# Another order of the steps in a fused feed-forward, attention and feed-forward block

## What was changed

The text of the order is rewritten; no step is added or taken away, and no step's instructions or waits are edited. In GpSimd's own sequence `half_bias`, which stood between `weight 4` and `weight 5`, now stands behind `norm 2`; `weight 7`, `weight 8` and `mask_rows` stand later, among the steps of `up 1`. In VectorE's sequence `stats 2` and `stats 3` now stand before `up 0 1`, which is where its first low part of the hidden layer is made. In the DMA queue's sequence (SyncE), the second part of chunk 1's keys, `load_keys 1 1`, stood behind the store at `sums 3` and now stands ahead of it; both stand behind `load_queries 1 1` and `max_rows 2`. What these steps wait for:

The diff:

```diff
--- before.py
+++ after.py
@@ -110,33 +110,36 @@
 
 
 ORDER_TEXT = """
-    stats 0-1, norm 0-1, weight 0, transpose 0-1, weight 1-4, up 0 0-2, half_bias, weight 5, stats 2, up 0 3-5,
-    norm 2, up 0 6-7, down 0 0 0, base 0, stats 3, transpose 2, down 0 0 1, weight 6, down 0 1 0, weight 7,
-    down 0 1 1, down 0 2 0-1, stats 4, norm 3, weight 8, norm 4, base 1, down 0 3 0, mask_rows, transpose 3,
-    down 0 3 1, stats 5, transpose 4, norm 5, up 1 0-2, base 2, transpose 5, up 1 3-4, qkv 0 0, parts 0 0, constants,
-    qkv 0 1, up 1 5-7, down 1 0 0, qkv 0 2, parts 0 1-2, qkv 0 3, down 1 0 1, down 1 1 0-1, down 1 2 0-1, parts 0 3,
-    down 1 3 0, stats 6, down 1 3 1, base 3, load_keys 0 0, stats 7, load_queries 0 0-1, norm 6, values 0 0, norm 7,
-    values 0 1, transpose 6-7, load_keys 0 1, maxima 0 0-1, qkv 1 0, parts 1 0, maxima 0 2, qkv 1 1, values 1 0,
-    maxima 0 3, qkv 1 2, parts 1 1, maxima 0 4-5, parts 1 2, qkv 1 3, values 1 1, split_max 0, maxima 1 0, max_rows 0,
-    maxima 1 1-2, parts 1 3, maxima 1 3-5, maxima 2 0, scores 0, maxima 2 1-2, scores 1, maxima 2 3, load_keys 1 0,
-    maxima 2 4-5, sums 0, load_queries 1 0, max_rows 1, maxima 3 0, split_max 1, scores 2, maxima 3 1, scores 3,
-    maxima 3 2, load_queries 1 1, maxima 3 3, sums 1-3, maxima 3 4, max_rows 2, maxima 3 5, scores 4, maxima 4 0-1,
-    scores 5, own_rows 0, load_keys 1 1, maxima 4 2-3, scores 6, sums 4, max_rows 3, maxima 4 4, gather 0,
-    split_max 2-3, scores 7, maxima 4 5-6, scores 8, maxima 4 7-8, split_max 4-5, sums 5-7, maxima 4 9, scores 9,
-    maxima 4 10-11, sums 8, maxima 4 12, scores 10, maxima 4 13, scores 11, maxima 5 0-1, scores 12, maxima 5 2,
-    sums 9-11, maxima 5 3, max_rows 4, scores 13, maxima 5 4, scores 14, maxima 5 5-6, scores 15, maxima 5 7, sums 12,
-    split_max 6, sums 13, maxima 5 8-9, scores 16, maxima 5 10, scores 17, maxima 5 11-12, sums 14-15, maxima 5 13,
-    scores 18-19, maxima 6 0-2, own_rows 1, sums 16-18, max_rows 5, maxima 6 3-4, gather 1, scores 20, maxima 6 5,
-    scores 21, maxima 6 6-7, sums 19, maxima 6 8, scores 22-23, maxima 6 9-11, scores 24, maxima 6 12, sums 20-23,
-    maxima 6 13, scores 25, gather 2, maxima 7 0-1, scores 26, maxima 7 2, sums 24, scores 27, maxima 7 3-4,
-    max_rows 6, scores 28, maxima 7 5, scores 29, attention 0 0, maxima 7 6-8, scores 30, sums 25-29, maxima 7 9,
-    split_max 7, gather 3, maxima 7 10, scores 31-32, maxima 7 11-12, scores 33, maxima 7 13, sums 30-31,
-    scores 34-35, sums 32-33, max_rows 7, scores 36-37, sums 34-35, attention 0 1, gather 4, scores 38, sums 36-37,
-    scores 39-40, project 0, scores 41, sums 38-39, gather 5-6, scores 42, project 1, stats 8, scores 43, sums 40-41,
-    scores 44-45, sums 42-43, norm 8, scores 46, transpose 8, scores 47, sums 44-45, base 8, sums 46-47, up 2 0,
-    attention 1 0, up 2 1-5, attention 1 1, up 2 6-7, down 2 0 0, project 2-3, stats 9, down 2 0 1, down 2 1 0,
-    norm 9, transpose 9, gather 7, store 0, down 2 1 1, up 3 0-7, down 3 0 0-1, down 3 1 0, store 1, down 3 1 1,
-    base 9
+    stats 0-1, norm 0-1, weight 0, transpose 0-1, weight 1-3, stats 2, weight 4, up 0 0, stats 3, weight 5,
+    up 0 1-5, norm 2, up 0 6, half_bias, up 0 7, down 0 0 0, norm 3, transpose 2, down 0 0 1, base 0, weight 6,
+    base 1, down 0 1 0-1, stats 4, norm 4, down 0 2 0, transpose 3, down 0 2 1, down 0 3 0-1, stats 5, norm 5,
+    weight 7, up 1 0, weight 8, up 1 1-3, transpose 4, constants, transpose 5, base 2, up 1 4-5, qkv 0 0,
+    parts 0 0, qkv 0 1, mask_rows, up 1 6, down 1 0 0, up 1 7, base 3, parts 0 1, qkv 0 2, parts 0 2, qkv 0 3,
+    down 1 0 1, down 1 1 0, parts 0 3, load_keys 0 0, down 1 1 1, stats 6, down 1 2 0, load_queries 0 0,
+    down 1 2 1, down 1 3 0-1, stats 7, values 0 0, norm 6, values 0 1, norm 7, load_keys 0 1, transpose 6-7,
+    maxima 0 0-1, load_queries 0 1, qkv 1 0, maxima 0 2, parts 1 0, qkv 1 1-2, values 1 0, maxima 0 3-4,
+    parts 1 1-2, maxima 0 5, qkv 1 3, values 1 1, max_rows 0, maxima 1 0-2, split_max 0, parts 1 3,
+    maxima 1 3-5, maxima 2 0-1, scores 0, load_keys 1 0, maxima 2 2-4, load_queries 1 0, maxima 2 5, sums 0,
+    max_rows 1, split_max 1, scores 1, maxima 3 0, own_rows 0, scores 2, maxima 3 1, load_queries 1 1,
+    maxima 3 2-3, max_rows 2, load_keys 1 1, scores 3, maxima 3 4, split_max 2, maxima 3 5, scores 4,
+    split_max 3, maxima 4 0-2, scores 5, sums 1, maxima 4 3, scores 6, sums 2, maxima 4 4-5, sums 3, scores 7,
+    maxima 4 6, max_rows 3, scores 8, sums 4, maxima 4 7, sums 5, maxima 4 8, split_max 4, sums 6, maxima 4 9,
+    scores 9, maxima 4 10-11, sums 7, maxima 4 12-13, sums 8, scores 10, gather 0, sums 9, maxima 5 0-1,
+    scores 11-12, maxima 5 2, sums 10, split_max 5, max_rows 4, maxima 5 3, scores 13, maxima 5 4-5, sums 11,
+    scores 14-15, maxima 5 6, sums 12, maxima 5 7-8, scores 16, maxima 5 9, sums 13-15, maxima 5 10, scores 17,
+    maxima 5 11, scores 18, maxima 5 12, sums 16, maxima 5 13, scores 19, maxima 6 0, sums 17, maxima 6 1-2,
+    scores 20, maxima 6 3, sums 18, own_rows 1, max_rows 5, scores 21, maxima 6 4, scores 22, maxima 6 5-6,
+    sums 19, maxima 6 7, scores 23, maxima 6 8, sums 20-22, maxima 6 9, scores 24, maxima 6 10-11, sums 23,
+    maxima 6 12, scores 25, maxima 6 13, sums 24, maxima 7 0-1, scores 26, gather 1, maxima 7 2, scores 27,
+    maxima 7 3-4, split_max 6, max_rows 6, scores 28, maxima 7 5, scores 29, maxima 7 6, gather 2-3, sums 25,
+    scores 30, attention 0 0, sums 26, maxima 7 7, sums 27-28, maxima 7 8, scores 31, maxima 7 9, scores 32,
+    split_max 7, maxima 7 10, sums 29, scores 33, maxima 7 11, sums 30-31, maxima 7 12, scores 34, maxima 7 13,
+    scores 35, sums 32, scores 36, sums 33, max_rows 7, scores 37, sums 34-35, attention 0 1, sums 36,
+    scores 38-39, sums 37, scores 40, project 0, scores 41, gather 4, project 1, sums 38-39, scores 42-43,
+    stats 8, sums 40-41, scores 44-45, sums 42, norm 8, transpose 8, scores 46-47, gather 5, sums 43-47,
+    gather 6, up 2 0, attention 1 0, up 2 1, gather 7, up 2 2-3, base 8, up 2 4-5, attention 1 1, store 0,
+    up 2 6-7, down 2 0 0, project 2-3, stats 9, down 2 0 1, norm 9, down 2 1 0, transpose 9, down 2 1 1,
+    up 3 0-7, base 9, down 3 0 0, store 1, down 3 0 1, down 3 1 0-1
 """
```

## What the kernel has to compute

```python
x = x + 0.5 * ffn(layernorm(x), proj1, proj1_bias, proj2, proj2_bias)      # x: (4, 1024, 256) f32, hidden 1024
x = x + attention(layernorm(x), Wq_sem, Wk_sem, Wq_geo, Wk_geo, Wv, Wo)
x = x + 0.5 * ffn(layernorm(x), proj1, proj1_bias, proj2, proj2_bias)

def ffn(x, proj1, b1, proj2, b2):
    h = gelu(x @ proj1.T + b1)                    # exact gelu
    return h @ proj2.T + b2

def attention(x, Wq_sem, Wk_sem, Wq_geo, Wk_geo, Wv, Wo):    # 16 heads
    q = concat([heads(x @ Wq_sem.T), rope(heads(x @ Wq_geo.T))], -1)     # 8 + 8 wide
    k = concat([heads(x @ Wk_sem.T), rope(heads(x @ Wk_geo.T))], -1)
    scores = where(causal, (q @ k.T) / sqrt(16), finfo(float32).min)     # 1024 x 1024 for each head
    return merge(softmax(scores) @ heads(x @ Wv.T)) @ Wo.T
```

## Where the time went without the edit

| | |
|---|---|
| time, median of 3 runs | 191.33 us (191.17 to 192.37) |
| span of the profiled execution, slowest core (core 2) | 190.2 us |
| spans of all cores | 185.5 to 190.2 us |
| granted TensorE clock, core 2 / core 4 (185.5 us) | 0.964 / 0.982 |
| busy on core 2: TensorE, VectorE, ScalarE, GpSimd | 87%, 66%, 52%, 29% |
| chain that ended last: TensorE, VectorE, ScalarE, DMA | 65%, 10%, 6%, 6% |

### One profiled run, no edit

One profiled execution on the slowest core, in us unless ns is written; L12 is line 12 of the kernel. 1 busy time (PEld: TensorE's weight loads), 2 busy tenths in 40 slices (PEclk: granted clock), 3 DMA queues, 4 the chain that ended last, 5 costly groups with the idle time before them and its releaser, 6 DMA issues.

```text
span 190.2 us, 3880 instructions; the slowest of 8 cores (185.5 to 190.2 us)
## 1 busy us (share of the span) xinstructions
PE 166.1 (87%) x1512; PEld 131.7 (69%) x1512; DVE 125.2 (66%) x238; ACT 99.1 (52%) x175; POOL 54.7 (29%) x104
## 2 busy tenths in 40 slices
PE   0489959999999998788999469999999999968993
PEld 0377859987899986565667236656666768967993
DVE  2744783877866465888999545999996046775340
ACT  3458853048584123233766325665869888641840
POOL 1304758962273620251520100010433131004000
PEclk9999996999999999969999957999999999999999
DMA  5996710067022349983478911000100111000101
GB/s 159 185 283 190 273 41 3 0 72 36 3 83 85 103 127 130 176 215 89 118 130 147 153 35 34 15 20 25 60 28 33 29 59 55 31 0 0 55 3 55
DMA packets 15690, 15.87 MB, mean 83 GB/s; under 512 B 1928, under 2 KB 14600, under 8 KB 15672
## 3 DMA queue, kind: packets, MB, share of 16 engines
q1 hardware_dynamic: 14712, 15.13, 32.4%
q0 software_dynamic: 816, 0.49, 3.6%
q10 hardware_dynamic: 144, 0.00, 0.0%
HBM read 12.13 MB, written 3.93 MB: 84 GB/s over the span
## 4 chain that ended last, share of the span: by engine, by line
PE 65%; DVE 10%; ACT 6%; DMA 6%; issue 4%; SPq 4%; POOL 3%; ACTq 0%; DVEq 0%; POOLq 0%
PE ring L749 18%; PE bank L749 12%; PE pv_ps L914 10%; PE bank L895 9%; PE ring L867 9%; DMA hb<-in_b 6%; SPq L407 2%; PE bank L898 2%; ACT g L558 2%; SPq L339 2%; DVE nmax L714 1%; PE ring L871 1%; POOL w L438 1%; DVE xn L643 1%; DVE res L690 1%
## 5 line engine op out<-in xcount | busy, mean ns | idle before, releaser
L599 ACT ACTIVATE behind_h<-bank 128x1024 f32<-128x1024 f32 (+3 forms) x48 | 37.7, 809 | 20.1 <-PE bank L898 14.3
L716 DVE TENSOR_REDUCE pmax<-ring 128x1 f32<-128x512 f32 (+1 forms) x56 | 35.3, 684 | 8.3 <-PE ring L867 6.4
L749 PE MATMUL ring<-xt,w 128*128 128x512 f32 (+1 forms) x192 | 37.2, 352 | 1.5 <-DVE xt L656 1.5
L749 PEld LDWEIGHTS ring<-xt,w 128*128 128x128 f32 x192 | 30.6, 196 | 7.0 <-issue 1.9
L867 PE MATMUL ring<-k_st,q_st 104*128 104x512 bf16 (+1 forms) x96 | 29.4, 358 | 6.3 <-issue 4.1
L661 DVE TENSOR_TENSOR h<-g,h 128x512 fp32r<-128x512 f32 (+1 forms) x32 | 19.2, 612 | 15.2 <-ACT h L548 15.2
L895 PE MATMUL bank<-q_st,k_st 107*128 107x256 bf16 (+3 forms) x192 | 27.1, 251 | 0.0
L749 PE MATMUL bank<-w,h 128*128 128x256 f32 x192 | 25.6, 293 | 0.0
L749 PEld LDWEIGHTS bank<-w,h 128*128 128x128 f32 x192 | 24.8, 199 | 0.5 <-DVE h L661 0.2
L558 ACT ACTIVATE g<-ring,b_sb 128x512 f32<-128x512 f32 (+1 forms) x32 | 18.5, 579 | 6.2 <-PE ring L749 5.1
L895 PEld LDWEIGHTS bank<-q_st,k_st 107*128 107x128 bf16 x192 | 17.4, 100 | 5.9 <-ACT behind_h L599 1.1
(11 more groups left out here) (85 smaller groups left out, 209.0 us busy)
## 6 DMA issues: line engine op xcount, KB each, us to landing
k_parts_d<-k_parts SPq DMA_DIRECT2D x4, 384.0 KB, 2.6
q_st<-q_parts_d SPq DMA_DIRECT2D x12, 96.0 KB, 3.4
k_st<-k_parts_d SPq DMA_DIRECT2D x2, 576.0 KB, 7.6
x<-in_x SPq DMA_DIRECT2D x4, 256.0 KB, 6.3
stage<-in_w1t SPq DMA_DIRECT2D x4, 256.0 KB, 5.6
stage<-in_w2t SPq DMA_DIRECT2D x2, 512.0 KB, 9.7
o_d<-o_sb SPq DMA_DIRECT2D x8, 128.0 KB, 1.7
q_parts_d<-q_parts SPq DMA_DIRECT2D x4, 192.0 KB, 2.5
```

The source lines that it names most:

```text
L599: nc.scalar.activation(probs[u % PROBS_RING][:, :, 0:w], st_ps[u % 2][:, :, 0:w], ACT.Exp, scale=SCALE).then_inc(exp_done, 1)
L716: nc.vector.tensor_reduce(pmax[:, grp, hs, i - 2, piece], src, axis=AX.X, op=ALU.max).then_inc(max_done, 1)
L749: done = nc.tensor.matmul(out, w(pw), acts(pa), start=first and n == 0, stop=last and n == len(PASSES) - 1)
```

## Timing with the edit

New time over old: 1.0112, so slower.

The new order is slower: 193.34 us (median of 10 runs, 192.26 to 194.05) against 191.44 us for the kernel before in the same rounds, ratio 1.0112 with a 95% interval of 1.0086 to 1.0137. The prediction was 188.3 us, faster. Some executions, in which the cores of one die show a lower clock than the others, are some per cent longer; they are left out of every ratio, and out of the times given for the two kernels that had the most of them (the first layer's new order alone, and the groups of `sums` taken apart).

The account below looks back on a forecast made before the run. The prediction took TensorE to bound the kernel, busy 87% of the span. Its terms summed as 191.3 - 2.0 - 0.8 - 0.3 = 188.2 us; it gave 188.3 us, range 185.0 to 191.8.

Parts of the forecast that it names:

- TensorE's work stays the same: Whole kernel: with unchanged work on TensorE, the new order can only shorten its idle places or open new ones.
- the finer interleaving: Around the second projections: steps alternate more finely, VectorE's amount of work is unchanged, so nothing was counted.
- the tail: End of the kernel: no gain or loss was counted there.
- 0.3 us of clock: After the wait before stage 5: clock granted at 0.66 for 10 us, costing 3.4 us; 0.3 us counted as gain.
- TensorE is then busy without a break until the end of the first layer: Start: halving the bias behind the third normalisation removes TensorE's 2.03 us transpose wait; about 2 us gained.
- way to the other side: First layer: VectorE's earlier statistics await loads, 2 us; later weight parts and mask rows delay projections, 1 us; time 192.5 us.
- The key load: Start of stage 5: chunk 1's second key load passes one 0.42 us store, cutting TensorE's 4.09 us wait by 0.5 to 1 us.

## Afterwards

### Why the prediction was wrong

**The main cause: the order from stage 5 on, for which the prediction had no cost.** This is the step that failed first. The prediction said that TensorE's work stays the same, so that a new order can only shorten or open places where TensorE stands idle; it counted nothing for the finer interleaving, nothing for the tail, and gave the stages from 5 on no term but 0.3 us of clock. With all from stage 5 on put back into the old order, and the rest of the change kept, the kernel took 191.50 us, ratio to before 0.9967 (0.9924 to 1.0009), against 193.34 us and 1.0112 (1.0086 to 1.0137) for the full change: 1.5% of the time, 2.8 us. The traces show where. TensorE's stretch from the start of stage 5 to the last mask matmul of the scores took 45.6 us in the new order and 43.6 us in the old one, both at full clock on every core: 2.0 us. The output projection of chunk 1 then came 11.6 us behind that mask matmul instead of 10.9 us: 0.7 us more. Together this is nearly the measured difference.

The 2.0 us are hardly idle time (0.2 us of it is). The time between two matmuls depends on which follows which: the new order goes over to the float32 matmuls of `sums` and back 23 times where the old one does 15 times, and each time costs 0.23 us. Added up over the groups that is 5.4 us against 3.5 us, 1.9 us of the 2.0 us. The rest nearly cancels: 0.3 us more between the other matmuls, 0.2 us less work, since the new order does one unit of scores more and one unit of `sums` fewer inside the stretch.

That the late order costs this much is shown by the run. That change-overs are nearly all of the 2.0 us is read from the traces, and only partly confirmed by moving `sums` alone: with four groups joined the overhead fell by 0.7 us, but the stretch by 0.4 us only and the time not measurably; with ten joined the stretch grew by 1.2 us, because exp ran out of buffers; with 16 more groups it grew by 5.0 us, 3.7 us of it change-overs and 1.6 us new idle time. Why a change-over costs 0.23 us stays open.

**The second cause: the step "TensorE is then busy without a break until the end of the first layer", and its 2.0 us.** The size was read on the slowest core alone. TensorE's wait for the third normalisation was 2.03 us on core 2 and 0.36 to 0.77 us on the seven others. It is gone on all of them, but VectorE's first low part of the hidden layer came 0.6 us later, behind waits for token loads (2.55 and 1.03 us on core 4), which the prediction had named as a way to the other side; 0.6 us were left when chunk 0 was done (38.0 against 38.6 us). Chunk 1 then lost 2.6 us: it was done at 68.7 us instead of 66.7 us. The change put GpSimd's low parts of two weights and its bias addition beside VectorE's normalisation, rotation and low parts, and VectorE's operations ended only behind GpSimd's: 1.70 us instead of 0.69 us for one subtraction, 2.4 us in all between 50 and 70 us, on every core. With those three GpSimd steps moved away the first layer was done at 66.0 us and the kernel took 191.72 us, ratio 1.0029 (0.9986 to 1.0072). The prediction summed what GpSimd no longer delayed at one place and did not ask over which VectorE operations its work would lie at the new one; its way to the other side did put 1 us on the later weight parts and mask rows, but as a delay of the projections. The Trainium skill, page "SBUF — State Buffer", section "SBUF: two separate sides", says that GpSimd and VectorE (in a two-port mode, or with two SBUF inputs beside a GpSimd operation that reads SBUF) take one pair of ports in turn: whichever starts first holds it, and "the other fully blocks". The trace agrees for subtractions with two SBUF inputs and for the normalisation of an SBUF tile (3.10 us for two; in the kernel before 1.56 us for two beside GpSimd's bias additions, and 0.72 us elsewhere), and a GpSimd memset of 1.81 us beside a low part of 0.69 us delayed nothing in the kernel before.

**The key load: the wait went, but by another way, and the clock was undersized.** The prediction took 0.5 to 1 us off the wait of 4.09 us before stage 5 because the second load of chunk 1's keys stands ahead of one store, and 0.3 us off the slow clock behind it. The load gained nothing: it went out 10.5 us after the chunk's first key load, as before (10.4 us), and landed 0.9 us later, because the first layer was late. Stage 5 starts when it lands in both orders. TensorE's wait shrank to 0.47 us on the slowest core since TensorE came to stage 5 later: the new order of the steps between the first layer and stage 5 has 10 change-overs to `sums` there instead of 5, and its other waits lie in shorter pieces. The late first layer did not do it: with the first layer's old order put back the wait was at most 0.6 us, and with the first layer's new order alone it was 2.1 to 4.4 us.

That was worth more than it looks. All 8 cores of the kernel before ran at a granted clock of 0.50 to 0.77 from 108 to 112 us, and all 8 after at 1.00. In the kernel with the first layer's new order alone, the stretch took 43.95 us on the two cores whose clock did not fall and 45.4 to 46.6 us on the six others; the median of the kernel before, the same order, is 46.1 us. So the fall cost about 2.1 us where the prediction counted 0.3 us. This gain hid part of the two losses.

**The sum as it was.** The prediction's terms add up to 188.2 us, and it gave 188.3 us. By the ratios of the kernels with one of them undone, the change as written lost 1.6 us in the first layer and 2.8 us from stage 5 on. With both undone the rest of the change took 189.47 us, ratio 0.9861 (0.9791 to 0.9930), 1.4% faster than before and near the forecast, but not for its reasons: by the medians of the cores the first layer was done only 0.3 us sooner, and 2.5 us came from the stages behind the key wait, 2.1 us of it from the clock. The 2.0 us at the start, the largest term, are not in it.

### What to carry to other kernels

When steps are reordered, the work of an engine stays the same but its time need not: count how often TensorE goes over between kinds of matmuls, and look at what VectorE does while a moved GpSimd operation runs. Read the size of a wait on all cores and not on the slowest alone. Ahead of a wait that ends by a DMA, a delay costs nothing on TensorE unless it also delays that DMA; follow the load's own chain, and not TensorE's. A group of small matmuls is worth joining only as far as the buffers of the engine that feeds it reach.

### What the runs showed of the hardware

- A change from bf16 matmuls of maxima or scores to the float32 matmuls of `sums` and back cost 0.23 us, nearly the same in all kernels (0.31 us from a 512-column matmul to `sums` instead of 0.22 us to the next of its kind; a group took 0.57, 1.00 and 1.43 us for one, two and three units).
- Behind a stand of TensorE of 2.3 to 5.3 us before stage 5 the clock fell to half (1.2 GHz) on all 8 cores of the kernel before. In the kernel with the first layer's new order alone it fell on six cores, behind stands of 2.7 to 4.4 us, and stayed at 2.4 GHz on two, behind stands of 2.05 and 2.82 us: a stand of this length need not be followed by a fall. With stands of at most 1.0 us, in the eight other kernels, it never fell at this place. The fall cost 1.5 to 2.7 us over the stages that followed.
- An operation of VectorE that lay over one of GpSimd ended 0.1 to 0.6 us behind it: 1.70 us instead of 0.69 us for a subtraction, and 1.38 and 1.80 us instead of 0.40 us for normalisations beside two GpSimd subtractions of 1.30 and 1.35 us.
